# First attention layer: where the bias by key is added for two of each four heads

**Trace summary.** The page is one execution under the profiler, slowest core; times in us unless marked ns, Lnnn a source line. Parts: engine busy times, 40 slices in busy tenths (PEclk is TensorE's granted clock), DMA queues, the critical chain, the costliest instruction groups (busy, mean ns, idle before and its releaser), DMA issues. The chain is left out here.

```text
span 3784.3 us, 90436 instructions
## 1 busy us (share of the span) xinstructions
PE 3287.4 (87%) x35156; PEld 2207.0 (58%) x35156; DVE 2755.0 (73%) x5838; ACT 2104.1 (56%) x4223; POOL 1252.9 (33%) x860
## 2 busy tenths in 40 slices
PE   5799999959995999999999999996599976698876
PEld 3455555538884566556566566564477752577742
DVE  4577777545555888888888888886587865687766
ACT  2255555533333666666666666664376643466643
POOL 0000000010001343343343343342588840787740
PEclk7699899959997999999999999998799998899998
DMA  3200000010001222222222222221000000000000
GB/s 108 89 24 20 24 20 23 4 40 1 0 0 42 51 52 50 57 52 51 56 53 50 57 53 51 57 52 24 29 2 1 0 6 28 1 2 1 2 7 22
DMA packets 316418, 119.52 MB, mean 32 GB/s; under 512 B 290723, under 2 KB 305451, under 8 KB 315372
## 3 DMA queue, kind: packets, MB, share of 16 engines
q1 hardware_dynamic: 316060, 114.49, 11.8%
HBM read 36.76 MB, written 10.53 MB: 12 GB/s over the span
## 5 line engine op out<-in xcount | busy, mean ns | idle before, releaser
L994 DVE CUSTOM_DVE_ANT_0 ps<-ps,a_later 128x1024 f32<-128x1024 f32 x512 | 625.5, 1222 | 211.0 <-PE ps L906 210.5
L1024 ACT ACTIVATE a_probs<-ps,a_row_min 128x1024 f32<-128x1024 f32 x512 | 573.0, 1119 | 332.1 <-DVE a_row_min L994 332.0
L1000 DVE STREAM_TRANSPOSE a_probs<-a_probs 128x1024 f32<-128x1024 f32 x512 | 635.5, 1241 | 1.7 <-ACT a_probs L1024 1.6
L906 PE MATMUL ps<-a_k_part,a_q_part 64*128 64x512 f32 x3072 | 489.6, 427 | 43.8 <-ACT a_probs L1024 43.0
L943 PE MATMUL ps<-a_probs,a_v_all 32*64 32x256 f32 x16384 | 508.7, 381 | 12.2 <-issue 10.6
L730 ACT ACTIVATE a_probs_T<-ps 128x512 f32<-128x512 f32 x576 | 312.4, 595 | 258.7 <-PE ps L584 217.5
L943 PEld LDWEIGHTS ps<-a_probs,a_v_all 32*64 32x64 f32 x16384 | 353.0, 131 | 149.5 <-issue 93.9
L871 POOL TENSOR_TENSOR a_q_part<-a_whole,a_q_part 128x512 fp32r<-128x512 f32 x128 | 161.3, 1282 | 807.8 <-ACT a_whole L1033 807.7
L906 PEld LDWEIGHTS ps<-a_k_part,a_q_part 64*128 64x128 f32 x3072 | 254.9, 186 | 268.7 <-issue 156.3
L672 DVE TENSOR_REDUCE a_maxima<-ps 128x1 f32<-128x512 f32 (+3 forms) x512 | 246.5, 503 | 130.3 <-PE ps L556 130.3
L1671 ACT ACTIVATE t_probs<-ps,t_minus_max,t_inv_norm 128x192 f32<-128x192 f32 x512 | 254.7, 507 | 69.0 <-DVE t_minus_max L1761 64.8
(11 more groups left out here) (228 smaller groups left out, 6579.8 us busy)
## 6 DMA issues: line engine op xcount, KB each, us to landing
a_v_all<-a_v_own SPq DMA_DIRECT2D x1024, 64.0 KB, 2.1
qk_dram<-pj_part SPq DMA_DIRECT2D x16, 512.0 KB, 3.3
a_q_rows<-qk_dram SPq DMA_DIRECT2D x192, 32.0 KB
a_k_rows<-qk_dram SPq DMA_DIRECT2D x192, 32.0 KB
mirrored<-bias_dram SPq DMA_DIRECT2D x2, 2048.0 KB
a_w_raw<-in_w_out SPq DMA_DIRECT2D x128, 32.0 KB, 2.1
e_w<-in_w SPq DMA_DIRECT2D x3, 1024.0 KB
x<-in_x_in SPq DMA_DIRECT2D x4, 512.0 KB, 6.4
```

The lines of the kernel that those rows point to most:

```text
L906: mm = pe.matmul(score_bank(k, c), q_parts[J % 2][of_q][rows, w * P:(w + 1) * P], k_parts[J % 2][of_k][rows, :], start=(m == 0), stop=(m = ...
L994: dve.tensor_tensor_reduce(out=two, in0=two, in1=later[:, at:at + SEQ], scale=1.0, scalar=3e38, op0=ALU.add, op1=ALU.min, accum_out=row_mi ...
L1000: dve.transpose(own, own).then_inc(turned, 1)
L1024: act.activation(probs[J % 2][:, w, :], two, ACT.Exp, bias=row_min[:, slot:slot + 1], scale=-1.0, accum_out=row_sum[:, J % 2, w:w + 1]).th ...
```

**Old kernel.**

- timed, median of 3: 3799.96 us (3783.11 to 3800.45)
- the profiled execution, its own time: 3786.54 us
- its span in the trace: 3784.3 us
- PE busy, whole span: 3287.4 us (87%)
- DVE busy, whole span: 2755.0 us (73%)
- ACT busy, whole span: 2104.1 us (56%)
- mean granted PE clock: 0.932
- L584, PE, identity matmuls: 1152, 302 ns each, 189.4 us busy
- L676, DVE, table added by query with a maximum: 576 (and their accumulator reads), 208.2 us busy
- L730, ACT, exponentials: 576, 595 ns each, 312.4 us busy; idle before them 258.7 us, 217.5 us of it ended by PE L584

**Computes.**

```python
sim = jnp.einsum('bhid,bhjd->bhij', q, k) * scale
pos = jnp.arange(n, dtype=jnp.int32)
rel_pos = pos[None, :] - pos[:, None]
buckets = _relative_position_bucket(rel_pos)
bias = rel_emb[buckets]
sim = sim + jnp.transpose(bias, (2, 0, 1))[None]
mask_value = -jnp.finfo(sim.dtype).max
causal_mask = jnp.triu(jnp.ones((n, n), dtype=bool), k=1)
sim = jnp.where(causal_mask[None, None], mask_value, sim)
attn = jax.nn.softmax(sim, axis=-1)
out = jnp.einsum('bhij,bhjd->bhid', attn, v)
```

**Change tried.** In half step 0 (keys of heads 2 and 3) nothing changes. In half step 1 (keys of heads 0 and 1) PE leaves the identity matmuls out, and DVE adds the bias into the PSUM bank from one fp32 table (`near_whole`), after the row maxima of heads 2 and 3; ACT's exponential of those heads waits for DVE instead of PE. The two fp32r tables hold only the heads that still use them, and the setup makes the low part for those alone.

```diff
@@ setup
+        def by_vector(n):
+            return n >= FLIPS and n % 2 == 1
...
-                for n, a, heads, bank, table in flips():
+                for n, bank, a, heads, own in flips():
                     act.wait_ge(flip_mm, n + 1)
-                    act.activation(two_heads(table[0][:, heads, :]), bank, ACT.Copy).then_inc(flip_out if a == 0 else flip_hi, 1)
+                    if a == 0:
+                        table = g.near_by_query[:, heads, :]
+                    else:
+                        table = g.near_parts[0][:, own, :] if by_vector(n) else g.near_whole[:, own, :]
+                    act.activation(two_heads(table), bank, ACT.Copy).then_inc(flip_hi, 1)
...
@@ class Quads
+        self.added = {}
+        for q in range(self.COUNT):
+            for s in range(self.STEPS):
+                for h in self.heads(0) if self.BIAS_BY_KEY[s] else ():
+                    self.added[q, s, h] = len(self.added)
+
+    def by_identity(self, s, half):
+
+        return half == 0 and len(self.BIAS_BY_KEY[s]) > 0
...
@@ attention0, tensor: by_keys
-                                           stop=not plan.BIAS_BY_KEY[s], tile_position=(32 * h, 0))
-                        if not plan.BIAS_BY_KEY[s]:
+                                           stop=(n == len(plan.BY_KEY[s]) - 1 and not plan.by_identity(s, half)),
+                                           tile_position=(32 * h, 0))
+                        if not plan.by_identity(s, half):
                             mm.then_inc(by_key, 1)
@@ attention0, tensor: biases
-                                               g.near_by_key[part][:, q % 4 * 4 + h, first:first + width], start=False,
+                                               g.near_parts[part][:, q % 4 * 2 + h - 2, first:first + width], start=False,
@@ attention0, tensor: the loop
-                                if plan.BIAS_BY_KEY[s]:
+                                if plan.by_identity(s, half):
                                     biases(G - 1, s, half)
@@ attention0, vector
+                def add_bias(q, s):
+
+                    for h in plan.heads(0):
+                        slot = plan.slot["probs", q, s, h]
+                        dve.wait_ge(by_key, slot + 1)
+                        for col, width, first in plan.BIAS_BY_KEY[s]:
+                            piece = key_bank(slot)[:, col:col + width]
+                            last = dve.tensor_tensor(piece, piece, g.near_whole[:, q % 4 * 2 + h, first:first + width], ALU.add)
+                        last.then_inc(biased, 1)
...
                             if plan.exists(G):
                                 for h in plan.heads(half):
                                     row_maxima(G, s, h)
+                            if half == 1 and plan.exists(G - 1) and plan.BIAS_BY_KEY[s]:
+                                add_bias(G - 1, s)
@@ attention0, scalar: exps
-                        act.wait_ge(by_key, slot + 1)
+                        if (q, s, h) in plan.added:
+                            act.wait_ge(biased, plan.added[q, s, h] + 1)
+                        else:
+                            act.wait_ge(by_key, slot + 1)
```

More of the change, by code:

```diff
@@ L135, in flips @@
                 a, heads = n // FLIPS, slice(2 * (n % FLIPS), 2 * (n % FLIPS) + 2)
-                yield n, a, heads, g.ps[:, 5 + n % 2, :], ((g.near_by_query,), g.near_by_key)[a]
+                own = slice(2 * (n % FLIPS // 2), 2 * (n % FLIPS // 2) + 2)
+                yield n, g.ps[:, 5 + n % 2, :], a, heads, own
+        def by_vector(n):
+            return n >= FLIPS and n % 2 == 1
         def two_heads(ap):
@@ L202, in _ @@
                 pe.wait_ge(bias_out, 1)
-                for n, a, heads, bank, table in flips():
+                for n, bank, a, heads, own in flips():
                     if n >= 2:
-                        pe.wait_ge(flip_out, n - 1)
+                        pe.wait_ge(flip_hi, n - 1)
+                    if n >= 2 and by_vector(n - 2):
+                        pe.wait_ge(flip_out, (n - 2 - FLIPS) // 2 + 1)
                     pe.matmul(bank, flip[:], two_heads(mirrored[:, a, heads, :]), start=True, stop=True).then_inc(flip_mm, 1)
@@ L239, in _ @@
                                   ALU.mult).then_inc(step, 1)
[L240 to L245, removed]
+                for n, bank, a, heads, own in flips():
+                    if by_vector(n):
+                        dve.wait_ge(flip_hi, n + 1)
+                        dve.tensor_tensor(two_heads(g.near_parts[1][:, own, :]), bank,
+                                          two_heads(g.near_parts[0][:, own, :]).bitcast(F32), ALU.subtract).then_inc(flip_out, 1)
 def norm_modulate(nc, g, layer, which, add_ga_bo=False, shift=False):
@@ L497, in attention0 @@
         by_key = sem("by_key")
+        biased = sem("biased")
         probs_done = sem("probs_done")
@@ L2119, in program @@
             g.near_by_query = first.enter_context(nc.sbuf_tensor("near_by_query", [P, HEADS, 2 * P], F32))
-            g.near_by_key = [first.enter_context(nc.sbuf_tensor(f"near_by_key{n}", [P, HEADS, 2 * P], F32R)) for n in range(2)]
+            g.near_whole = first.enter_context(nc.sbuf_tensor("near_whole", [P, HEADS // 2, 2 * P], F32))
+            g.near_parts = [first.enter_context(nc.sbuf_tensor(f"near_parts{n}", [P, HEADS // 2, 2 * P], F32R)) for n in range(2)]
             g.ident_r = first.enter_context(nc.sbuf_tensor("ident_r", [P, P], F32R))
```

**Outcome.** Slower: a run takes 9.4% more time than it did.

The changed kernel takes 4150.25 us (4149.21 to 4151.86), against 3794.64 us (3783.11 to 3800.45) for the kernel before in the same comparison: a ratio of 1.0936, with a 95% interval of 1.0896 to 1.0975. That is 356 us more, over three times the 105 us that a time of 3900 us would have meant.

What follows compares the result with a forecast made beforehand. PE was taken to bound the attention, busy 33.25 of a quad's 34.98 us. Six steps in 16 quads losing about 1.15 us each add 110 us, the setup returns 1 or 2: 3900 us, range 3825 to 3960.

Steps and rivals of the forecast that it cites:

- the chain: Attention, half step 1 into next half step 0: head 3's keys wait for head 0's bias and exponential; 1.0 to 1.5 us lost.
- The direction: Whole kernel: slower by over 0.5%, chance 0.78; within 0.5%, chance 0.10.
- the sum of the six waits in 16 quads: Attention: six steps in each of 16 quads lose about 1.15 us each, 96 x 1.15 = 110 us.
- The rival that stood against it: Attention: DVE's order and the banks hide the wait, quads run at DVE's 33.2 us, time 3771 us; faster by over 0.5%, 0.12.
- The 4.8 us of TensorE's time that a quad was to shed: Attention quad: 18 of 36 pairs of identity matmuls leave PE, about 36 x 0.13 = 4.8 us of its busy time.
- VectorE's additions: Attention quad: DVE gets 18 additions, 12 of 256 columns and 6 of 128, costing 5.6 us.
- The setup: Setup ahead of the attention: gives back 1 or 2 us.

**Why the prediction was wrong.**

**The main cause.** The measured loss of 356 us has two parts. The exponentials of heads 0 and 1 now wait for additions that VectorE makes only after the maxima of two other heads, and TensorE waits for the bank that these exponentials free. And its granted clock is low: 0.61 over the attention, where it was 0.92 before. With about 1400 filler matmuls whose results are overwritten, which held the clock at 1.00 in all twelve quads measured, and the additions and their wait untouched, the kernel took 3919.25 us. That is 118 us over the kernel before it (3800.84 us) and 231 us under the changed kernel. So roughly a third of the loss is the chain at full clock, and roughly two thirds are the fallen clock.

**The chain was foreseen, and its size was nearly right.** The prediction said that head 3's keys would come 3.4 us after the start of half step 1, against 1.9 before, and that 96 such steps cost 110 us. The trace of the changed kernel has 3.71 us in such a step, and the run at full clock left 118 us. In a step where one piece of the bias is added 1.0 to 1.4 us were forecast, and 1.41 us were measured at full clock; in one with two pieces 1.2 to 1.5 were forecast, and 1.66 measured. The 118 us can hold a little of the filler's own time. The kernel before, on the other hand, does not run at full clock throughout: its quads took 35.44 us at a clock of 1.00 and 37.75 us on average, against 44.7 us in most quads of the run at full clock (45.46 us on average). By that the chain costs 7.7 us in a quad against the average and 9.3 us against the full clock, which is 1.55 us in each of six steps where 1.15 were forecast. That 118 us come so near to 110 is thus in part luck: the waits were sized too small, and the kernel before was taken to run at full clock.

**The direction was right; the step that failed is the sum of the six waits in 16 quads, 96 times 1.15 us, taken as the whole loss.** It priced the wait and left TensorE's own matmuls at their old durations, so the fallen clock was priced at nothing, where it carried about 231 of the 356 us. Every one of those durations was read in a quad with a granted clock of 1.00. No term of the sum asked what 1.4 us of idleness in every step does to that clock. After the change four identity matmuls of 256 columns take 1.22 us in one step, where four took 0.74, and one product with the values takes 1.90 us instead of 1.05. These stand in line behind the wait, so the chain itself grows when the clock falls.

The trace of the kernel before had the price: one quad (423.44 to 466.25) ran at a mean clock of 0.78 and took 42.81 us, against 35.44 at 1.00. And it had the sign: between 740 and 800 us, at the end of the attention and just behind it, PE was busy 37 of 60 us and the clock was 0.71. The Trainium skill, in "TensorE: Matmul & The Clock Gate", the part on the clock gate, says that the lower clock is the default state and that activity releases it. The section on PSUM-queue depth-cycling of the same page of the Trainium skill tells of a kernel in which short idle times of TensorE between groups of matmuls make the clock go to and fro. This case's trace agrees with the second: the waits ahead of the keys' matmuls are at most 1.8 us each, TensorE is busy 80% of the attention (784 of 980 us), and the clock, 0.61 on average, goes from 0.99 in one stretch of 2.5 us (720 to 722.5 us) to 0.50 in the next.

**The rival that stood against it was wrong too.** The strongest way to a faster kernel was: the chain is hidden, and a quad runs at VectorE's 33.2 us. With the bias of the two heads left out, so that nobody waits, a quad took 41.0 us and the kernel 3837.0 us, 1.0% slower than before (0.7 to 1.3%). With as many additions made where nobody waits for them it took 3860.42 us. The 4.8 us of TensorE's time that a quad was to shed were nearly right as work: in quads at a clock of 0.96 it was busy 31.12 us in the run with the additions made elsewhere, against 34.7 to 35.1 before, about 4 us less. But the clock fell with it, to 0.76 between 155 and 775 us without the additions and to 0.80 with them, and the best quads were no shorter than before: 36.8 us at 0.87 without the additions and 36.1 us at 0.96 with them, against 35.4 to 36.9 us in seven of the twelve quads before. So even with the chain gone, these two forms of the change gained nothing of the 4.8 us.

**VectorE's additions were priced well.** 5.6 us in a quad were forecast; VectorE's busy time per quad rose from 28.5 to 33.7 us, 5.2 us. They are not the cost in themselves: made at the same place in the order, but without the wait, they left the kernel 290 us faster than the changed one.

**The setup gave nothing back.** One or two microseconds were forecast; in the traces the first exponential of the attention started at 159.8 us, against 158.5 before.

**What was shown and what was not.** That the wait for the additions makes most of the loss is shown by the two runs without it, 313 and 290 us faster than the changed kernel, and by the one with the additions moved between the two maxima: that left every engine's instructions as they were and took 97 us off. But not all of the clock's fall comes from the wait: without it, the removed identity matmuls alone left the clock at 0.76, against 0.92 before. That the clock carries most of the loss is shown by the filler matmuls. What it is in TensorE's activity that lets the clock fall, whether single idle times, their sum or the number of matmuls, is not separated by these runs.

**What to carry to other kernels.**

Where an engine is relieved of work and then has to wait for the engine that took it over, write down the whole round, from the bank that must be freed to the instruction that needs it, and compare the place in the order where the new step stands with where the old one stood. Then price the round a second time with TensorE's durations at 1.2 GHz: a loop that runs at full clock may not do so once a wait stands in every step, and the trace before can hold quads or steps at both levels, as this one did, which show what each costs. To learn how a loss splits between a wait and the clock, fill the wait with matmuls that are overwritten, but no more of them than the wait can hold, or the filler becomes the new limit.

**What the runs showed of the hardware.**

- More work made the kernel faster: 960 matmuls of 256 columns in the waits took it from 4150 to 4028 us, and 1398 took it to 3919 us. The granted clock of the attention went from 0.61 to 0.80, and to 1.00 in each of the twelve quads measured.
- Less work made it slower than the kernel before: without the 576 identity matmuls and without anything in their place, the clock between 155 and 775 us fell from 0.92 to 0.76, and the kernel took 3837 us against 3804.
- Within a step the clock could be high where TensorE stood idle and low where it worked: from 720 to 722.5 us of the changed kernel it was busy 0.75 us at a clock of 0.99, and in the 2.5 us behind that it was busy throughout at 0.50. Of 15 stretches of 2.5 us between 645 and 745 us in which it was busy throughout, 11 were at 0.50.
- The clock did not need a long standstill to fall. In the changed kernel no wait of TensorE for ScalarE ahead of the keys was longer than 1.8 us, and the pattern of high and low clock repeated from quad to quad: the means of twelve quads lay between 0.58 and 0.70, and their lengths within 60.7 to 61.7 us.
